# A graph-attention kernel on eight cores: projections by head, a shorter LayerNorm, two-graph score steps and new engine orders

**Profiler page.** One profiled execution on the slowest core, in us unless ns is written; L12 is line 12 of the kernel. 1 busy time (PEld: TensorE's weight loads), 2 busy tenths in 40 slices (PEclk: granted clock), 3 DMA queues, 4 the chain that ended last, 5 costly groups with the idle time before them and its releaser, 6 DMA issues. The chain is left out here.

```text
span 123.3 us, 2185 instructions; the slowest of 8 cores (121.4 to 123.3 us)
## 1 busy us (share of the span) xinstructions
PE 111.4 (90%) x724; PEld 96.2 (78%) x724; DVE 92.9 (75%) x225; ACT 74.9 (61%) x202; POOL 61.0 (49%) x62
## 2 busy tenths in 40 slices
PE   6959999997999999999999999999999999999200
PEld 2439657566899998998999998999989998879100
DVE  4237742999989999999869955878488945687970
ACT  4241227996989969959599506275959077375300
POOL 3143837875999875354444120031446536049680
PEclk9999559999999999999999999999999999999955
DMA  2799989200000000000000000000000000200205
GB/s 49 167 218 312 375 162 230 89 3 0 3 0 0 0 5 0 0 0 5 0 0 0 0 5 0 0 0 3 8 0 0 3 0 0 85 0 5 85 0 170
DMA packets 6587, 6.11 MB, mean 50 GB/s; under 512 B 816, under 2 KB 6448, under 8 KB 6576
## 3 DMA queue, kind: packets, MB, share of 16 engines
q1 hardware_dynamic: 6576, 5.97, 17.4%
HBM read 4.92 MB, written 1.05 MB: 48 GB/s over the span
## 5 line engine op out<-in xcount | busy, mean ns | idle before, releaser
L1098 POOL TENSOR_TENSOR h_l<-elu_out,h_h 128x512 fp32r<-128x512 f32 x13 | 16.9, 1302 | 19.0 <-ACT h_h L784 13.7
L590 PE MATMUL bank<-wout_h,h_h 128*128 128x256 f32 x64 | 18.9, 295 | 0.0
L592 PE MATMUL bank<-wout_h,h_l 128*128 128x256 f32 x64 | 18.1, 283 | 0.0
L591 PE MATMUL bank<-wout_l,h_h 128*128 128x256 f32 x64 | 18.1, 283 | 0.0
L458 PE MATMUL bank<-g_h,wheads_h 128*128 128x256 f32 x48 | 13.9, 289 | 0.0
L459 PE MATMUL bank<-g_l,wheads_h 128*128 128x256 f32 x48 | 13.6, 283 | 0.0
L460 PE MATMUL bank<-g_h,wheads_l 128*128 128x256 f32 x48 | 13.6, 283 | 0.0
L920 DVE SCALAR_TENSOR_TENSOR elu_out<-elu_exp,bank 128x512 f32<-128x512 f32 x16 | 10.7, 680 | 3.4 <-ACT elu_exp L717 3.2
L692 ACT ACTIVATE z<-z,z_shift 128x128 f32<-128x128 f32 x32 | 12.4, 395 | 0.1
L591 PEld LDWEIGHTS bank<-wout_l,h_h 128*128 128x128 f32 x64 | 12.2, 191 | 0.2
L590 PEld LDWEIGHTS bank<-wout_h,h_h 128*128 128x128 f32 x64 | 12.2, 191 | 0.2
(11 more groups left out here) (126 smaller groups left out, 308.3 us busy)
## 6 DMA issues: line engine op xcount, KB each, us to landing
z<-in_L_gnn_W_heads_dram SPq DMA_DIRECT2D x4, 256.0 KB, 6.6
elu_out<-in_L_gnn_W_out_dram SPq DMA_DIRECT2D x2, 512.0 KB, 8.5
x_in<-in_x_dram SPq DMA_DIRECT2D x3, 256.0 KB, 9.2
out_dram<-z SPq DMA_DIRECT2D x3, 256.0 KB, 2.1
z<-in_W_heads_T_dram SPq DMA_DIRECT2D x2, 256.0 KB, 6.6
w_f<-in_L_gnn_w_dram SPq DMA_DIRECT2D x2, 256.0 KB, 8.9
x_in<-in_x_dram SPq DMA_DIRECT2D x2, 128.0 KB, 4.2
ao_all<-in_L_gnn_a_out_dram SPq DMA_DIRECT2D x1, 256.0 KB, 10.8
```

The lines of the kernel that those rows point to most:

```text
L590: pe.matmul(psum, h1_h[:, p % 2, head, o, cols], wo_h[:, k, :], start=(k == 0), stop=False)
L591: pe.matmul(psum, h1_h[:, p % 2, head, o, cols], wo_l[:, k, :], start=False, stop=False)
L592: mm = pe.matmul(psum, h1_l[:, p % 2, head, o, cols], wo_h[:, k, :], start=False, stop=(k == KH - 1))
L1098: pool.tensor_tensor(place, value, high_part.bitcast(F32), ALU.subtract).then_inc(done["pool"], 1)
```

**Timings so far.**

| | before |
|---|---|
| time, median of 2 runs | 125.4 us (125.32 to 125.48) |
| the profiled execution: its own time | 125.21 us |
| span of its slowest core (all: 121.4 to 123.3) | 123.3 us |
| TensorE busy | 111.4 us (90%) |
| VectorE busy | 92.9 us (75%) |
| ScalarE busy | 74.9 us (61%) |
| GpSimd busy | 61.0 us (49%) |
| TensorE clock granted on that core, mean | 0.95 |

**Reference program.**

```python
h = jnp.maximum(_layernorm(x, axis=-1), 0.0)

def _gat_heads(x, adj, W, a):
    # x: [B,N,F], W: [H,F,O], a: [H,2O] -> [B,H,N,O]
    O = W.shape[-1]
    Wh = jnp.einsum('bnf,hfo->bhno', x, W)
    f1 = jnp.einsum('bhno,ho->bhn', Wh, a[:, :O])
    f2 = jnp.einsum('bhno,ho->bhn', Wh, a[:, O:])
    e = f1[:, :, :, None] + f2[:, :, None, :]
    e = jnp.where(e > 0, e, LEAKY_ALPHA * e)
    e = jnp.where(adj[None, None] > 0, e, NEG_INF)
    attn = jax.nn.softmax(e, axis=-1)
    return jnp.einsum('bhnm,bhmo->bhno', attn, Wh)

h = jax.nn.elu(_gat_heads(h, adj, W_heads, a_heads))     # 4 heads of 256
h = jnp.transpose(h, (0, 2, 1, 3)).reshape(B, N, -1)
out = jax.nn.elu(_gat_heads(h, adj, W_out[None], a_out[None])[:, 0])
ffn = jnp.maximum(out @ w1 + b1, 0.0) @ w2 + b2
y = ffn + out
y = (y - mean(y)) / jnp.sqrt(var(y) + LN_EPS) * ln_gamma + ln_beta
result = x + y
```

**Patch.** The projections of graphs 0 and 1 are made by head (one step a head, 256 columns) instead of by two heads (512 columns), copied as before in halves, and stand at other places of the order. Graphs 0 and 1 get their LayerNorm in one VectorE operation, and the ReLU moves to the copy behind the transposes. A score tile of graphs 2 to 7 holds two heads of both graphs of a pair; the transposed probabilities are kept for two pairs. Head 3's weights are loaded behind graph 1. The warming products go from 12, 2 and 1 to 10. All four orders are new. Code that only fits the waits to this is included.

```diff
--- before.py
+++ after.py
@@ -30,37 +30,37 @@
 UNITS2 = ((0, 2), (2, 2), (4, 2), (6, 1), (7, 1))
 ALONE = 3
 BY_PE = 2
-WARM = (12, 2, 1)
+WARM = (10,)
 
 
 PE_ORDER = """
-    warm0@0 hT0@0 wT2@1 warm1@2 wT3@2 wa0@3 wa1 wa2 wa3 Q0@4 F0@5 Q1@6 hT1@7 S0@0 hT2@1 F1@2 Q2@3 F2@4 S1@5 Q3@7
-    S2@6 PT0@0 hT3@1 hT4@2 S3@3 PT1@4 F3@5 F4@0 W0@7 W1@1 W2@6 S4@2 PT2@3 W3@4 PT3@5 S5@0 S6@7 G4@2 G5@1 Na0@3 Na1@5
-    PT4@0 S7@7 G6@6 G7@2 G8@4 Nb0 Nb1 W4@1 PT5@7 W5@0 G9@6 G10@2 PT6@4 G11@3 PT7@5 R0@7 W6@1 W7@6 W8@0 W9@4 W10@2
-    W11@7 Na2@3 Nb2 Na3@5 Na4@1 Na5@6 G12@0 G13@4 G14@2 G15@7 P2_0@3 Nb3 O0@0 Nb4 R1@4 Nb5 oT0@2 W12@3 R2@7 P2_1@5
-    W13@4 W14@0 W15@1 P2_2@2 Mb0@6 O1@5 Ma0@7 O2@3 Na6@4 Y0@2 Na7@6 oT1@0 oT2@1 Nb6 Nb7 R3@7 Mb1@5 Ma1@3 R4@2 Ma2@0
-    Y1@1 P2_3@4 P2_4@7 Mb2@6 O3@5 O4@3 Y2@2 oT3@0 oT4@4 warm2@1 Ma3@7 Mb3@1 Mb4@6 Ma4@5 Y3@3 Y4@2
+    warm0@0 hT0@1 Q2@2 wT2@3 wT3@4 Q3 hT1@5 wa0@6 Q6@7 wa1 wa2 wa3 Q4@0 F0@1 F1@3 Q0@5 S0@4 S1@6 hT2@1 Q1 F2@3 Q5 Q7
+    hT3@4 S2@6 S3@1 F3@5 PT0@3 PT1@2 hT4@4 S4@6 S5@0 F4@5 W0@1 W1@3 PT2@4 W2@2 PT3@7 S6@6 S7@0 W3@5 G4@1 G5@4 G6@7
+    G7@3 Na0@6 PT4@2 Na1@5 PT5@0 Nb0 Nb1 G8@1 G9@2 PT6@0 G10@4 G11@7 R0@3 W4@1 W5@2 W6@6 PT7@4 W7@3 W8@7 W9@1 W10@0
+    G12@2 G13@6 W11@4 P2_0@3 G14@5 G15@2 O0@7 Na2@3 Na3@1 Nb2 Nb3 W12@6 W13@0 R1@5 oT0@2 W14@7 Na4@3 W15@4 Na5@5
+    P2_1@2 Nb4 Nb5 Ma0@6 Mb0@0 R2@1 O1@7 Na6@2 Na7@4 P2_2@6 Y0@3 O2@5 oT1@1 Nb6 Nb7 Mb1@0 Ma1@7 R3@6 R4@3 oT2@1 Y1@0
+    Mb2@5 P2_3@7 P2_4@6 Ma2@2 O3@3 O4@4 Y2@1 oT3@0 oT4@7 Mb3@5 Ma3@6 Ma4@2 Mb4@3 Y3@4 Y4@0
 """.split()
 ACT_ORDER = """
-    LNr0 whH2 hTe0 whH3 wTe3 whH1 Fh0 woH1 LNr2 Qe1 Su0 Hh2 Fh1 woH3 Se0 Fh2 Qe2 Su1 LNr3 Se1 Hh4 Qe3 Su2 hTe4 Su3
-    Se2 Fh3 Fh4 Se3 We0 We1 Su4 Wh0 PTe2 PTe3 Se4 We2 Su5 Su6 Wn3 We3 Wh2 PTe4 Su7 Se5 Gh6 Gh7 Se6 Se7 Nh0 PTe5 We4
-    Gh9 We5 Gh10 PTe6 Gh11 Wh5 Ru0 PTe7 We6 Re0 Wn7 Wh6 We7 Wn8 We8 Wh7 We9 Wh8 Wn10 Wn11 We10 We11 Wh11 Nh2 Gh12
-    Gh13 Gh14 Gh15 P2e0 Oe0 Ru1 Nh4 Re1 Wn12 Ru2 We12 Re2 Wh12 Wn13 Wn14 We13 We14 P2e2 On1 We15 Wh14 Mae0 Oe1 Wh15
-    Oe2 oTe1 oTe2 Yn0 Nh6 Ru3 Nh7 Re3 Mbe1 Mae1 Ru4 Re4 P2e3 P2e4 Mbe2 Oe3 Oe4 Yn1 oTe3 oTe4 Mae3 Mbe3 Mbe4 Mae4 Yn2
+    hTe0 wTe2 whH0 Fh0 whH2 Fh1 LNr2 Su0 Su1 hTe2 Se0 Fh2 LNr3 Se1 Su2 LNr4 Fh3 Su3 PTe0 Se2 Se3 Su4 Su5 Fh4 We0
+    PTe2 We1 PTe3 Se4 Wn2 Wn3 Su6 We2 We3 Se5 Su7 Gh4 Gh5 Gh6 PTe4 PTe5 Se6 Gh7 Gh8 Se7 Gh9 Gh10 Gh11 Nh0 Ru0 PTe6
+    We4 We5 We6 Re0 We7 Wh4 Wh5 Gh12 Wn8 Nh1 Wn9 We8 We9 P2e0 Gh13 Wn11 Gh14 Wh8 We10 On0 We11 Oe0 Wn12 We12 Wh11
+    Ru1 oTe0 Wn13 We13 Re1 We14 Wn15 Nh3 We15 P2e1 Ru2 Mbe0 Re2 On1 Oe1 P2e2 On2 Oe2 Mbe1 Ru3 Nh6 Ru4 Nh7 Re3 Re4
+    Yn0 P2e3 Mbe2 P2e4 Mae2 On4 Oe3 Oe4 Yn1 oTe3 oTe4 Mbe3 Mae4 Yn2
 """.split()
 DVE_ORDER = """
-    LNs0 LNb0 wTe2 LNs1 whL3 LNb1 LNr1 MK0 whH0 waS0 LNs2 Qe0 woH0 LNb2 Fl0 hTe1 woH2 hTe2 Sm0 LNs3 Fl1 LNs4 Sr0
-    LNb3 Fl2 Sm1 LNb4 LNr4 Hh3 Sr1 PTe0 hTe3 Sm2 PTe1 Sm3 Hl2 Sr2 Wn0 Fl3 Fl4 Wn1 Sr3 Wv0 Wv1 Wh1 Sm4 PTl2 Wn2 PTl3
-    Gh4 Gh5 Wv2 Sr4 Gl4 Wv3 Gl5 Wh3 Sm5 PTl4 Sm6 Sm7 Sr5 Gh8 Gl6 Gl7 Gl8 Nd0 Sr6 Nd1 Sr7 Wn4 Nh1 PTl5 Wn5 Wv4 Gl9
-    Wh4 Wv5 PTl6 Gl10 Gl11 PTl7 Wn6 Rm0 Wv6 Rr0 Rp0 Wv7 Wn9 Wv8 Wv9 Wl8 Wh9 Wl9 Wv10 Wv11 Nd2 Wh10 Wl10 Gl12 Gl13
-    Gl14 Gl15 Nd3 Nh3 On0 Nd4 Ov0 Rm1 Nd5 Rr1 Rp1 oTe0 Nh5 P2e1 Rm2 Wv12 Rr2 Rp2 Wv13 Wh13 Mbe0 Wn15 Wv14 Wv15 On2
-    Ov1 ob1 Ov2 Yb0 Yst0 Ynb0 Nd6 Nd7 Rm3 Rr3 Rp3 Rm4 Mae2 Rr4 Rp4 Yb1 Yst1 On3 On4 Ynb1 Ov3 Ov4 Yb2 Yst2 ob3 Ynb2
-    Yb3 Yst3 Yb4 Yst4 Yc3 Ye3 Yc4 Ye4
+    LNs0 LNr0 LNs1 LNr1 hTe1 wTe3 MK0 waS0 LNs2 woH0 Fl0 whH1 woH1 LNb2 Fl1 whL0 LNs3 Sm0 Sm1 LNb3 LNs4 Qe0 Fl2 Qe1
+    LNb4 Sr0 whH3 hTe3 Sr1 woH2 Qe2 woH3 Sm2 Fl3 Sm3 hTe4 Hh2 PTe1 Sr2 Sp2 Qe3 Sr3 Hh3 Wn0 Wn1 Fl4 Sm4 Wv0 PTl2 PTl3
+    Wh0 Wv1 Sr4 Wh1 Sm5 Wl1 xb0 Wv2 Wv3 Wh2 Wh3 Sr5 Wl2 Wl3 Sm6 Gl4 Sm7 PTl4 PTl5 Sr6 Gl5 Gl6 Gl7 Nd0 Nd1 Gl8 Gl9
+    Gl10 Sr7 Sp7 Wn4 Gl11 Wn5 Wv4 Rm0 Wn6 Hh4 PTl6 Wv5 Wv6 Wn7 Rr0 PTe7 PTl7 Wh6 Wl4 Wl5 Wl6 Rp0 Wv7 Wh7 Gl12 Wv8
+    Wv9 Wl7 Gh15 Wn10 Gl13 xb4 Wv10 Gl14 Gl15 Ov0 Wh9 Nd2 Nd3 Wl9 Nh2 Wv11 Wh10 Rm1 Wl10 Wv12 Wv13 Wl11 Wn14 Wh12
+    Rr1 Rp1 Wv14 Wv15 Wl12 Wh13 Wl13 Nd4 Nd5 Mae0 Nh4 Nh5 Wh14 Rm2 Wl14 Rr2 Rp2 Wh15 Ov1 ob0 Yb0 oTe1 Yst0 Nd6 Nd7
+    Ov2 Mae1 ob1 Rm3 Rm4 oTe2 Rr3 Rr4 Rp3 Ynb0 Rp4 Yb1 Yst1 On3 ob2 Ynb1 Ov3 Ov4 Yb2 Yst2 Mae3 ob3 ob4 Ynb2 Mbe4 Yb3
+    Yst3 Yb4 Yst4 Yc3 Yc4 Ye3 Ye4
 """.split()
 POOL_ORDER = """
-    LNp0 whL2 LNp1 whL0 whL1 LNp2 woL0 woL1 woL2 woL3 LNp3 LNp4 Sp0 xb3 Sp1 Hl3 xb2 xb0 Sp2 Hl4 Sp3 xb1 Wl0 Wl1 xb4
-    Sp4 Wl2 Wl3 Sp5 Sp6 Sp7 Wl4 Wl5 Wl6 Wl7 Wl11 ob0 Wl12 Wl13 Wl14 Wl15 ob2 Yp0 Yg0 Yo0 Yp1 ob4 Yg1 Yp2 Yo1 Yg2 Yp3
-    Yp4 Yo2
+    LNp0 LNp1 LNp2 whL1 whL2 LNp3 LNp4 Sp0 Sp1 woL0 woL1 woL2 whL3 Sp3 woL3 Hl2 xb1 Wl0 Hl3 Sp4 Sp5 xb2 Sp6 Hl4 xb3
+    Wl8 Wl15 Yp0 Yp1 Yg0 Yo0 Yg1 Yp2 Yo1 Yg2 Yp3 Yo2 Yp4
 """.split()
 ORDERS = {"pe": PE_ORDER, "act": ACT_ORDER, "dve": DVE_ORDER, "pool": POOL_ORDER}
...
@@ -154,7 +154,7 @@
 
 
         pt_f = sb("pt_f", [P, GP, H * P])
-        pt_h, pt_l = both("pt", [P, 2, H * P])
+        pt_h, pt_l = both("pt", [P, 2, GP, H * P])
         g_h, g_l = both("g", [P, 2, KF, H, GP, P])
         elu_exp = sb("elu_exp", [P, 2, OB * PN])
         elu_out = sb("elu_out", [P, 4, OB * PN])
...
@@ -278,15 +278,22 @@
         def turned_h_parts(n):
             return (graphs(ht, UNITS1[n]).rearrange("p b k c -> p (b k c)"), bank_of[f"hT{n}"][:, 0:UNITS1[n][1] * F])
 
+        def probs_of(tile, t):
+
+            p, half = divmod(t, GP)
+            return tile[:, p % 2, :, :].rearrange("p b (h n) -> p h b n", h=H)[:, half * 2:half * 2 + 2, :, :]
+
         def probs_parts(t):
-            return pt_f[:, t, :] if t < GP else pt_h[:, t % 2, :], bank_of[f"PT{t}"][:]
+            if t < GP:
+                return pt_f[:, t, :], bank_of[f"PT{t}"][:]
+            return probs_of(pt_h, t), bank_of[f"PT{t}"][:].rearrange("p (a b n) -> p a b n", a=H // 2, b=GP)
 
         def turned_wheads_parts(h):
             return flat(wheads_t[:, h * OB:(h + 1) * OB, :]), bank_of[f"wT{h}"][:]
 
         def projected_parts(n):
             t, half = divmod(n, 2)
-            return flat(wh1[:, t, half * 2:half * 2 + 2, :]), bank_of[f"Q{n}"][:]
+            return flat(wh1[:, t, half * 2:half * 2 + 2, :]), bank_of[f"Q{2 * n}"][:]
 
         def attended_parts(n):
             t, k = divmod(n, KF)
@@ -317,14 +324,14 @@
 
         def wait_probs(eng, t):
             eng.wait_ge(pt_mm, t + 1)
-            if t >= 2 * GP:
-                eng.wait_ge(g_mm, KF * (t - 1 - GP))
+            if t >= 3 * GP:
+                eng.wait_ge(g_mm, KF * GP * (t // GP - 2))
 
         def wait_turned_wheads(eng, h):
             eng.wait_ge(wt_mm, h - BY_PE + 1)
 
         def wait_projected(eng, n):
-            eng.wait_ge(q_mm, q_place[n] + 1)
+            eng.wait_ge(q_mm, max(q_place[2 * n], q_place[2 * n + 1]) + 1)
 
         def wait_attended(eng, n):
             p = n // (KF * GP)
@@ -396,9 +403,9 @@
             load_x(0)
             with nc.allow_non_contiguous_dma("a few score weights for each partition"):
                 sp.dma_start(a_cols[:], a_heads).then_inc(a_loaded, 16)
-            for h in range(BY_PE, H):
-                load_wheads(h)
+            load_wheads(BY_PE)
             load_x(1)
+            load_wheads(BY_PE + 1)
             for h in range(BY_PE):
                 load_wheads_t(h)
             sp.dma_start(adj_i, adj).then_inc(adj_loaded, 16)
@@ -437,7 +444,7 @@
                               "oT": ot_copied, "Ma": ma_relu, "Mb": mb_relu}[stage]
                     name = {"hT": "hTe", "PT": "PTe", "wT": "wTe", "Q": "Qe", "Na": "Nh", "P2_": "P2e", "oT": "oTe", "Ma": "Mae",
                             "Mb": "Mbe"}[stage]
-                    wait_step(pe, copied, f"{name}{n}")
+                    wait_step(pe, copied, f"{name}{n // 2 if stage == 'Q' else n}")
                 elif stage == "R":
                     pe.wait_ge(r_leaky, sum(UNITS2[n]))
                 elif stage != "warm":
@@ -494,13 +501,11 @@
 
             def project_first(n):
 
-                t, half = divmod(n, 2)
+                t, h = divmod(n, H)
                 wait_step(pe, ht_copied, f"hTe{unit_of(UNITS1, t)}")
-                for h in (2 * half, 2 * half + 1):
-                    pe.wait_ge(wheads_loaded[h], 16)
-                psum = free_bank(f"Q{n}")[:].rearrange("p (h o) -> p h o", h=2)
-                whole(psum, [(ht[:, t, k, :], wheads_f.rearrange("p (h k) o -> p h k o", k=KF)[:, 2 * half:2 * half + 2, k, :])
-                             for k in range(KF)]).then_inc(q_mm, 1)
+                pe.wait_ge(wheads_loaded[h], 16)
+                psum = (free_bank(f"Q{n}") if h % 2 == 0 else bank_of[f"Q{n - 1}"])[:, h % 2 * O1:(h % 2 + 1) * O1]
+                whole(psum, [(ht[:, t, k, :], wheads_f[:, h * KF + k, :]) for k in range(KF)]).then_inc(q_mm, 1)
 
             def turn_h(n):
                 first, count = UNITS1[n]
@@ -528,6 +533,18 @@
                 psum = free_bank(f"S{t}")
```

(38 more changed lines are left out.)

**Estimate beforehand.** TensorE, busy nearly without a gap from about 14 us, was taken to set the end by its stream's start and length. Sum: 125.4 - 0.9 - 1.0 - 1.1 - 0.2 + 0.3 = 122.5 us, range 119.8 to 125.6.

**Outcome.** Slower: a run takes 3.5% more time than it did.

| | before | after |
|---|---|---|
| time, median | 125.34 us (10 runs, 124.40 to 126.52) | 129.67 us (11 runs, 129.03 to 129.92) |
| ratio | | 1.0354, 95% interval 1.0321 to 1.0388 |
| profiled execution's own time | 125.21 us | 129.37 us |
| spans of the cores | 121.4 to 123.3 us | 124.9 to 127.0 us |
| busy: TensorE, VectorE | 111.4, 92.9 us | 113.0, 105.7 us |

A forecast was written before the change was run, and what follows sets the result against it.

The forecast's parts named there:

- the 2.9 us of gain: Whole kernel: savings in the head and score tiles, less later head-3 weights, were to take 125.4 us to 122.5 us.
- the placing of the moved work: Some ten low-part subtractions go from GpSimd to VectorE without gain; most fall after 60 us, where VectorE should have room.
- the slower side, VectorE as the limit: Between 24 and 60 us ten moved operations would cost VectorE 6.8 us, time near 129 us; slower by over 2%: 0.13.
- VectorE busy without a gap from about 14 us on: From about 14 us to the last product, VectorE is nearly always busy with TensorE: 15.62 of 16.00 us between 44 and 60.
- The size of one operation: Each low-part subtraction moved from GpSimd (1302 ns) takes 0.68 us on VectorE.
- The head: The kernel's start, where TensorE and VectorE have slack: a 1.48 us weight wait and a clock averaging 0.76 (14 to 24 us).
- the projection in the wait: One head's projection fills the gap ahead of the head-3 transposes, so about 0.9 us leaves TensorE's later stream.
- the clock: More projections run before the slow stretch of 14 to 24 us, taking back 1.0 of the 1.9 us lost there.
- a dropped warming product: Leaving out the late warming product on TensorE saves 0.2 us.
- the later weights of head 3: In the head, head-3 weights load behind the second graph, which costs 0.3 us.
- The score tiles: In six score tiles, four 256-column products replace one 512-wide and four 128-wide: 0.2 us saved a tile, 1.1 us in all.

**Why the prediction was wrong.**

Forecast was 122.5 us, faster by 2.3%; measured were 129.67 us against 125.34, slower by 3.5%. The 7.2 us between forecast and result are, nearly, the 2.9 us of gain that never reached the end, 2.7 us lost in the middle and 1.5 us lost in the tail.

**The main cause.** Around 44 to 54 us VectorE was already full before the change (9.86 of 10 us), and the change gave it three low-part subtractions and one residual addition that GpSimd had done, together 4.5 us. TensorE waited for the banks and the probabilities behind them: 62 products in those 10 us instead of 77. With the work of these four left out of the changed kernel, the stretch of TensorE's list from G7 (the end of the first attention of graphs 2 and 3) to Y2 (the third unit's last product) took 66.1 instead of 68.7 us, and TensorE was busy 10.00 of 10 us. With the four moved to VectorE in the kernel before and nothing else, the time rose by 1.6% (1.1 to 2.0), 1.95 us. The second cause is one more operation of the same kind in the tail: the addition of b2 for the third unit took VectorE 1.75 us just ahead of the ELU that TensorE waited for. Put back on GpSimd, the time fell from 129.67 to 128.40 us. In all, 2.7 us were lost by Y2 and 1.5 us behind it.

**The step that failed** was the placing of the moved work. The prediction put its cost at nothing: "most fall after 60 us, where I expect VectorE to have room". That was true by count and not by cost. Three of the subtractions and one addition fall before 54 us, ahead of what TensorE waits for, and cost 2.6 to 2.7 us; one more addition stands in the tail and cost about 1.5. The prediction also named the slower side, VectorE as the limit, with a time near 129 us and a chance of 0.13. The mechanism of that case is the one that came about, but its time was met by luck: it charged ten subtractions of 0.68 us, 6.8 us in all, and kept the 2.9 us of gain, where five operations cost 4.2 us and no gain was left. The chance was too low for an engine that the profile shows full, and each moved operation could have been looked up in the new VectorE list: the subtraction Wl1 and the addition xb0 stand directly ahead of the ELU step Wv2, the addition ob2 directly ahead of the last LayerNorm's bias (Ynb1) and the ELU step Ov3.

**The gains were put in at their full size,** on the ground that TensorE's list sets the end. But the other engines had no slack to follow a faster TensorE: between 24 and 34 us of the changed kernel VectorE was busy 9.75 and ScalarE 9.89 of 10 us. At G7, with equal work counted, the changed kernel was level with the one before (43.7 against 43.8 us, medians of six cores), and nothing of the foreseen 2.9 us was there; what kept back which part of them, no run separates. The prediction also has VectorE busy without a gap from about 14 us on; between 14 and 24 us it was busy for 5.79 of 10 us in the kernel before.

**The size of one operation** was right for the median and off where it mattered. The 0.68 us was a subtraction beside which GpSimd worked on a single column. Across the changed kernel the same 128x512 subtraction took from 0.65 to 1.53 us (view of the tile, min/median/max in ns):

```profile
L1052 DVE TENSOR_TENSOR h_l<-elu_out,h_h x13: 653/686/1525, 43.3 to 94.7; 128x512 fp32r<-128x512 f32 x13
```

and the 128x256 addition took 1.26 us beside a GpSimd multiplication of 1.49 us, but 0.41 us in the run that moved the four in the kernel before, where GpSimd was idle at that moment. The Trainium skill, "SBUF — State Buffer", section "Who interferes with whom", says that a VectorE instruction with two inputs in SBUF contends with a GpSimd instruction that reads SBUF. By that rule an addition moved to VectorE takes longer while GpSimd reads SBUF for the work that stayed there; the two traces agree, with 1.26 us against 0.41.

**The head.** Foreseen were 1.8 us in all: 0.9 from the projection in the wait, 1.0 from the clock, 0.2 from a dropped warming product, less 0.3 for the later weights of head 3. At F2 (the score rows of the third unit, 23.9 us in both kernels) the changed kernel was ahead by one score tile, 0.85 us; no run separates the terms. The wait of 1.48 us that the projection was to fill was that of the slowest core alone, on the others it was 0 to 1.06 us. The weights of head 3 came some 0.3 us later, as foreseen (the transposes that wait for them began at 8.1 us instead of 7.8, medians of the cores that waited). The gain from the clock came on some cores only: on three no low stretch was granted in the head, F2 ended at 21.6 to 21.9 us on the two of them with complete records, 2 us earlier, and these cores ended after 124.9 to 125.1 us. The other five had the lower level for a while in the head as before and ended after 125.2 to 127.0 us, and the slowest core is the metric. Even the cores without it were slower than the slowest before (123.3).

**The score tiles.** Foreseen were 0.2 us for each of six, entered as 1.1. The trace has 0.84 us a tile before and 0.71 after: 0.13, in all 0.8 us. None of it, nor the lead of 0.85 us from the head, was left at G7. Between 24 and 44 us TensorE was idle for 0.8 to 1.1 us before, by core, and for 1.1 to 1.8 us after, mostly waiting for ScalarE and VectorE; the rest went into other steps of that stretch that took longer, and why they did isn't shown. With the score steps by graph again the kernel took 129.48 us, the same.

**What the prediction left out** was the tail, 1.5 us, where no change was looked for.

**What stays open.** Giving the four back to GpSimd in the changed kernel did not help: the time was 129.78 us. There two of them stood ahead of the sixth set of probabilities that TensorE turns (PT5), and TensorE waited 1.9 us for GpSimd. In the kernel before they stood there too, and that set was ready at 49.9 us; but its TensorE reached it only at 52.7 us, that of the changed order already at 47.7. So the four cost time on VectorE where they stand now, and with the new order of TensorE two of them cost time on GpSimd too, where they had stood before. Some order that places them better may exist; none was tried. Why the clock fell once more in that kernel, around 50 us on five of eight cores, while waits of about 1 us in the changed kernel had left it high, isn't known either. With the four left out the time itself (129.06 us, 127.66 to 129.56) was too uneven to show the gain; the interval from G7 to Y2 shows it.

**What to carry to other kernels.**

Before work moves to an engine, look at the stretch where it lands, not at the engine's total. Where the busy share is near 1, an operation ahead of something that the critical engine waits for can cost a good part of its length: here 2.95 us of moved work cost 1.95 us in the old order, and 4.5 us of it cost 2.6 in the new one. Read the new order list for what stands right behind the moved operation, and for how much earlier the critical engine now asks for it. Moving the work back may only move the wait, so test the cause by leaving the work out, or by moving it alone in the old kernel.

**What the runs showed of the hardware.**

- A VectorE operation on 128x2 values took 0.16 us in the tail of the kernel before (the row below) and 1.21 us in the tail after (at 112.50 us), while GpSimd worked on 128x512 values:

```profile
109.51 0.16 DVE L971 SCALAR_TENSOR_TENSOR nbias<-mv,rstd 128x2 f32<-128x2 f32 x1
```

- GpSimd got slower too: in the changed kernel its 128x512 subtraction took 1.48 us and its multiplication 1.49 us beside VectorE's subtraction and addition (42.5 to 45.4 us), 1.29 and 1.04 us elsewhere.
- A VectorE LayerNorm operation on 128x256 values took 1.86 us while GpSimd cleared 128x2048 values for 1.80 us, and 0.41 us without that (the run with the four left out, and the changed kernel, core 3 of each).
- A low clock in the middle of dense work is possible: with the four operations back on GpSimd the granted clock was 0.72 between 48 and 54 us on one core, around a 1.9 us wait, and cores with it needed 1.4 us more from G7 to Y2 (69.6 against 68.2 us).
- Identical programs on eight cores differed by 2.1 us in one execution: the three cores whose clock was not lowered in the head ended after 124.9 to 125.1 us, the five others after 125.2 to 127.0 us.
